# Holding GpSimd's gathers out of TensorE's transposes and Gram products in a DLRM kernel

## The chip, the cores and the metric

The kernel runs on one core of a Trainium2 chip. The metric is the time of one execution on the device, in microseconds (us). Three runs of the kernel before gave 380.87, 382.04 and 382.43 us; the median is 382.04 us.

The engines are TensorE (PE in the profile; PEld is its weight load), VectorE (DVE), ScalarE (ACT), GpSimd (POOL) and SyncE (SP). They run their own instruction streams and meet at semaphores.

## The reference, cut to what matters

For each of 2048 samples, 27 embedding rows of 128 numbers are looked up, all pairs of them are multiplied, and three dense layers follow:

```
e = jnp.stack([tbl_f[ids[:, f]] for f in range(27)], axis=1)       # (2048, 27, 128)
inter = jnp.einsum('bfd,bgd->bfg', e, e)                           # Gram matrix per sample
x = inter.reshape(B, 27 * 27)[:, TRIL_IDX]                         # its 351 pairs below the diagonal
z = jnp.concatenate([bottom, x], axis=1)
h = jnp.concatenate([z, bottom], axis=1)                           # 607 columns
h = relu(h @ W_top1 + b_top1)                                      # 512
h = relu(h @ W_top2 + b_top2)                                      # 256
y = h @ W_top3                                                     # 1
```

(In the source the stack is written out table by table.) Ten of the tables are small (eight of 1000 rows, two of 1250). The others have up to 125,000 rows.

## The kernel before, in words

**Two ways to fetch a row.** The ten small tables are held on chip, and their rows are selected with TensorE: VectorE makes one-hot matrices out of the ids (`one_hot`), and TensorE multiplies them with the table, in a high and a low part (`select`, L389). The other 17 are gathered from HBM: GpSimd issues one indirect DMA for each table and each tile of 128 samples (L359). That makes 16 tiles x 17 = 272 gathers, of 128 rows of 512 bytes each, all in one loop on GpSimd's queue, tile after tile.

**Stages.** The 2048 samples are 8 halves (`h`) of 256, each with two tiles: the even tile 2h and the odd tile 2h+1. TensorE's order in half h is fixed by the code:

1. `select`: from h = 1 on three sets, with 8, 8 and 10 one-hots (26 in a half). In half 0 there are six sets with 50 one-hots in all, because the tables are loaded and split there too.
2. `rows(2h)` (L401): the 17 gathered blocks of the even tile are transposed, in five groups of 3, 3, 4, 3 and 4. Four groups stand behind the second set and one behind the third. Then comes the bottom's transpose.
3. `mlp2(h-2)`, the second dense layer, 24 matmuls (L459 to L461).
4. `products(2h)` (L416): the Gram matrices of the even tile, 128 small matmuls.
5. `mlp3(h-2)`, `rows(2h+1)`, then `mlp1(h-1)`, the first dense layer, 48 matmuls (L442 to L444), then `products(2h+1)`.

Layer 1 stands only in halves 1 to 6 and the parts for h-2 only from half 2 on. What is left of the layers follows the last half.

**Buffers.** `emb` has two slots of one tile (`TILE_SLOTS`). A gather for tile t may start a group as soon as `rows(t-2)` has transposed that group (semaphore `filled`). TensorE waits for the gathers of a group with `gathered`. ScalarE and VectorE copy the transposed rows into `embT`; ScalarE copies the Gram matrices out (`extract`, L683), SyncE stores them to HBM and loads them back as columns of pairs (`load_packs`, L280).

**Semaphores that the change uses.** `onehot_used` counts one-hots that TensorE has consumed (`OH_AT[h]` is the count at the start of half h, so `OH_AT[1]` is 50 and each later half adds 26). `filled` counts finished PSUM banks (`is_filled(engine, "rows", t, g)` waits for group g of tile t). `grammed` counts quarters of `products` (`GRAMS` = 4 in a tile).

Of the kernel before, what the change touches and what calls it, by code (L numbers as in the profile page):

```python
# [34 lines left out]
def dlrm_tower(nc, bottom, ids, sel_ids, gather_tables, select_tables, w_top1, b_top1, w_top2, b_top2, w_top3, out):  # L35
# [20 lines left out]
    for f in range(1, NF):  # L56
        k, g = f * (f - 1) // 2, 0
        while g < f:
            n = min(f - g, P - k % P)
# [10 lines left out]
    NGR = -(-NGA // 4)  # L70
# [5 lines left out]
    for rows in shapes:  # L76
        of_shape = [i for i in range(NSEL) if select_tables[i].shape[0] == rows]
        FOURS += [(of_shape[a:a + 4],) + table_chunks(rows) for a in range(0, len(of_shape), 4)]
    K = FOURS[0][1]
    assert all(k == K for _, k, _ in FOURS) and all(four[-1] - four[0] == len(four) - 1 for four, _, _ in FOURS)  # L80
    CHUNKS = [table_chunks(t.shape[0])[1] for t in select_tables]
    CHUNK_AT = [sum(CHUNKS[:i]) for i in range(NSEL)]

    TWOS = [(four[a:a + 2], k, chunks) for four, k, chunks in FOURS for a in range(0, len(four), 2)]
    TWOS = TWOS[:1] + TWOS[-1:] + TWOS[1:-2] + [([i], k, chunks) for four, k, chunks in TWOS[-2:-1] for i in four]
    TABLE_ORDER = [i for two, _, _ in TWOS for i in two]


    PIECE = BANK // D
    PIECES = [(TABLE_ORDER.index(i), a, min(PIECE, CHUNKS[i] - a)) for two, _, chunks in TWOS for a in range(0, chunks, PIECE) for i in two]  # L90
    SPLIT_BY = [max(p for p, (x, _, _) in enumerate(PIECES) if x == n) + 1 for n in range(NSEL)]
    PIECES_OF = [[p for p, (n, _, _) in enumerate(PIECES) if TABLE_ORDER[n] in two] for two, _, _ in TWOS]
# [3 lines left out]
    OH_AT = [sum(len(one) for one in ONEHOTS[:h]) for h in range(HALVES + 1)]  # L96
    ROW_IDS = sorted({c for _, _, c in FOURS})
    ROW_AT = {c: sum(x for x in ROW_IDS if x < c) for c in ROW_IDS}
    GRAMS = P // QUADS // SPAN
# [64 lines left out]
    with ExitStack() as ctx:  # L164
# [3 lines left out]
        def sem(name):  # L168
            return ctx.enter_context(nc.semaphore(name))
# [74 lines left out]
        onehot_used = sem("onehot_used")  # L244
        filled = sem("filled")
        freed = [sem(f"freed_{b}") for b in range(BANKS)]
        grammed = sem("grammed")
# [15 lines left out]
        def is_filled(eng, *key):  # L263
            eng.wait_ge(filled, fill[key])
# [11 lines left out]
        def load_packs(eng, h, packs, loaded):  # L276

            both = grams[2 * h:2 * h + 2].rearrange("t s f g n -> (t s) f g n")
            for f, g, n, c, k in packs:
                eng.dma_start(packed[k:k + n, c, :].rearrange("k (s n) -> k s n", s=2 * QUADS),  # L280
                              both[:, f, g:g + n, :].rearrange("s k n -> k s n")).then_inc(loaded[c], 16)
# [60 lines left out]
        @block.gpsimd  # L342
        def _(pool):
            for c in ROW_IDS:
                pool.iota(row_id[:, ROW_AT[c]:ROW_AT[c] + c], pattern=[[1, c]], base=0, channel_multiplier=c).then_inc(row_id_ready, 1)
            pool.wait_ge(ident_zeroed, 1)
            pool.affine_select(out=ident[:, :], in_=ident[:, :], compare_op=ALU.not_equal, fill=1.0,
                               base=0, pattern=[[-1, P]], channel_multiplier=1).then_inc(ident_ready, 1)
            pool.wait_ge(ids_loaded[0], 16)
            for t in range(TILES):  # L350
                if t == 2:
                    pool.wait_ge(ids_loaded[1], 16)
                if t == ID_SLOTS:
                    pool.wait_ge(ids_loaded[2], 16)
                for g, features in enumerate(GROUPS):
                    if t >= TILE_SLOTS:
                        is_filled(pool, "rows", t - TILE_SLOTS, g)
                    for f in features:
                        pool.indirect_dma_start(  # L359
                            out=emb[:, t % TILE_SLOTS, f, :], out_offset=None, in_=gather_tables[f],  # L360
                            in_offset=bass.IndirectOffsetOnAxis(ap=ids_all[:, t % ID_SLOTS, f:f + 1].bitcast(U32), axis=0),
                        ).then_inc(gathered[t % TILE_SLOTS][g], 16)
            pool.wait_ge(packed_split, CH * (HALVES - 1))
            pool.wait_ge(stored, 16 * QUADS * TILES)
            load_packs(pool, HALVES - 1, POOL_PACKS, packs_pool)
# [447 lines left out]
```

## Time and profile before

| | |
|---|---|
| median of 3 runs | 382.04 us (380.87 to 382.43) |
| span of the profiled execution | 633.3 us |
| TensorE busy in that span | 402.0 us (63%) |
| GpSimd busy in that span | 262.1 us (41%) |
| mean granted TensorE clock | 0.827 |

The page gives the profiled execution's time as its span alone, 633.3 us. It is 251 us longer than the timed runs, so this profile can't be read as a picture of them without a correction. Durations of single instructions, the order of the work, and stretches without holes can be read directly. The idle time of an engine that the rows put down to "issue" or to "remote" (nothing that the profile knows released it) has to be looked at with care.

### The profile page before, as it was taken

What the parts mean: (1) busy time and instruction counts of PE and PEld (TensorE: products, weight loads), DVE (VectorE), ACT (ScalarE), POOL (GpSimd) and SP (SyncE); (2) the same over time, 40 slices, a digit from 0 to 9 for tenths busy, and PEclk for the clock granted to TensorE, in tenths of its full rate; (3) what the DMA queues carried; (4) which work ended last, traced back from release to release, by engine and by line L of the source; (5) the groups of instructions that cost most, each with busy time, mean ns of one, the idle gap of its engine ahead of it and who ended that gap; (6) DMA issues with size and microseconds to landing.
All of it is one profiled execution on the core that took longest, in us unless ns stands there. A gap on an engine that the chain in (4) does not pass through costs nothing.

```text
span 633.3 us, 10256 instructions
## 1 busy us (share of the span) xinstructions
PE 402.0 (63%) x4321; PEld 374.0 (59%) x4321; DVE 254.0 (40%) x341; ACT 144.4 (23%) x268; POOL 262.1 (41%) x283
## 2 busy tenths in 40 slices
PE   2207655492738928298465956469392892839997
PEld 2206543492727918197464955469381992829986
DVE  3117955191315704074040921338040560407422
ACT  3204722020302213112311123012130221311521
POOL 6761447317370364505463073712646045550010
PEclk9999967597668969599595996769776896959999
DMA  8812652114221232114121241211321132211021
GB/s 200 174 50 77 175 167 77 52 28 135 55 55 40 64 104 65 41 40 128 35 75 28 45 134 47 61 39 36 127 64 53 36 81 84 64 40 39 9 61 9
DMA packets 44889, 45.76 MB, mean 72 GB/s; under 512 B 32720, under 2 KB 35558, under 8 KB 43948
## 3 DMA queue, kind: packets, MB, share of 16 engines
q1 hardware_dynamic: 33646, 26.52, 16.3%
q0 software_dynamic: 8896, 17.89, 10.9%
q10 hardware_dynamic: 2302, 0.70, 0.5%
q8 instruction: 34, 0.56, 0.4%
q14 instruction: 11, 0.09, 0.0%
HBM read 39.52 MB, written 5.55 MB: 71 GB/s over the span
## 4 chain that ended last, share of the span: by engine, by line
PE 50%; issue 20%; another core or an unknown queue 18%; ACT 5%; DVE 4%; DMA 2%; SPq 0%; ACTq 0%; DVEq 0%
PE work L389 21%; PE gram L416 16%; PE work L401 3%; PE work L442 2%; PE work L443 2%; PE work L444 2%; DVE onehot L536 2%; ACT embT L506 2%; ACT embT L675 2%; DMA inter<-in_tbl 1%; PE work L470 1%; DVE tab_lo L521 1%; DMA misc<-in_bottom 1%; PE work L459 1%
## 5 line engine op out<-in xcount | busy, mean ns | idle before, releaser
L359 POOL DMA_INDIRECT emb<-in_tbl,ids_all x272 | 258.2, 949 | 304.9 <-PE work L401 217.7
L536 DVE TENSOR_TENSOR onehot<-ids_bc,row_idf 125x1024 fp32r<-125x1024 int32 (+2 forms) x232 | 199.4, 921 | 94.0 <-PE work L389 60.9
L416 PE MATMUL gram<-embT 128*54 128x52 f32 x2048 | 110.3, 264 | 161.7 <-issue 134.6
L389 PE MATMUL work<-onehot,tab_hi 125*128 125x256 f32 x672 | 172.8, 296 | 51.2 <-DVE onehot L536 26.0
L416 PEld LDWEIGHTS gram<-embT 128*54 128x54 f32 x2048 | 93.9, 179 | 181.5 <-issue 164.2
L389 PE MATMUL work<-onehot,tab_lo 125*128 125x256 f32 x672 | 169.2, 291 | 0.0
L389 PEld LDWEIGHTS work<-onehot,tab_hi 125*128 125x128 f32 x672 | 133.8, 199 | 57.0 <-DVE onehot L536 32.4
L389 PEld LDWEIGHTS work<-onehot,tab_lo 125*128 125x128 f32 x672 | 134.3, 200 | 0.0
L675 ACT COPY embT<-work 128x512 f32<-128x512 f32 (+1 forms) x41 | 30.4, 795 | 163.5 <-PE work L389 98.9
L569 DVE SCALAR_TENSOR_TENSOR x_lo<-work,x_hi 128x512 fp32r<-128x512 f32 x16 | 11.0, 691 | 103.9 <-ACT x_hi L708 72.6
L683 ACT COPY inter<-gram 118x416 f32<-118x416 f32 x64 | 32.3, 506 | 66.5 <-remote 33.6
L506 ACT COPY embT<-work 128x512 f32<-128x512 f32 (+1 forms) x64 | 36.4, 623 | 25.8 <-remote 16.5
L708 ACT ACTIVATE x_hi<-work 128x512 fp32r<-128x512 f32 x14 | 8.4, 597 | 144.7 <-remote 129.9
L442 PE MATMUL work<-x_hi,w_hi 128*128 128x256 f32 (+1 forms) x128 | 36.9, 288 | 0.8 <-DVE x_lo L601 0.8
L606 DVE TENSOR_TENSOR x_lo<-work,x_hi 128x256 fp32r<-128x256 f32 x8 | 3.4, 424 | 84.6 <-ACT x_hi L702 72.8
L443 PE MATMUL work<-x_lo,w_hi 128*128 128x256 f32 (+1 forms) x128 | 36.2, 283 | 0.0
L444 PE MATMUL work<-x_hi,w_lo 128*128 128x256 f32 (+1 forms) x128 | 36.2, 283 | 0.0
L401 PE MATMUL work<-ident,emb 128*128 128x128 f32 x272 | 35.8, 278 | 0.0
L401 PEld LDWEIGHTS work<-ident,emb 128*128 128x128 f32 x272 | 31.1, 145 | 0.9
L506 DVE COPY embT<-work 128x384 f32<-128x384 f32 x16 | 8.9, 559 | 46.1 <-PE work L401 45.0
L442 PEld LDWEIGHTS work<-x_hi,w_hi 128*128 128x128 f32 (+1 forms) x128 | 24.5, 191 | 1.1 <-DVE x_lo L601 1.0
L443 PEld LDWEIGHTS work<-x_lo,w_hi 128*128 128x128 f32 (+1 forms) x128 | 24.5, 192 | 0.0
(56 smaller groups left out, 220.9 us busy)
## 6 DMA issues: line engine op xcount, KB each, us to landing
ids_bc<-in_sel_ids SPq DMA_DIRECT2D x7, 1280.0 KB
grams<-inter SPq DMA_DIRECT2D x64, 84.5 KB
emb<-in_tbl,ids_all POOLq DMA_INDIRECT x272
misc<-in_tbl SPq DMA_DIRECT2D x3, 448.0 KB
inter<-in_tbl SPq DMA_DIRECT2D x3, 448.0 KB
ids_bc<-in_sel_ids SPq DMA_DIRECT2D x4, 256.0 KB, 5.2
misc<-in_bottom SPq DMA_DIRECT2D x8, 128.0 KB
raw_hi<-in_tbl SPq DMA_DIRECT2D x1, 560.0 KB
```

The source lines that it names most:

```text
L359: pool.indirect_dma_start(out=emb[:, t % TILE_SLOTS, f, :], out_offset=None, in_=gather_tables[f], in_offset=bass.IndirectOffsetOnAxis(ap= ...
L389: mm = nc.tensor.matmul(out, part[0:k, CHUNK_AT[f] + c, :], onehot[0:k, at % RING, i * HALF:(i + 1) * HALF], start=(c == 0 and i % 2 == 0 ...
L401: last = nc.tensor.transpose(out[:, j * P:(j + 1) * P], emb[:, t % TILE_SLOTS, f, :], ident[:, :])
L416: last = nc.tensor.matmul(gram[side * SIDE:side * SIDE + TWO * NF, n % 2, q, 0:COLS], two.rearrange("d s f -> d (s f)"), two[:, :, 0:NG], ...
L442: nc.tensor.matmul(out, w1_hi[0:k, c, cols], x_hi[0:k, at, :], start=(n == 0 and m % 2 == 0), stop=False, skip_group_check=True)
L443: nc.tensor.matmul(out, w1_hi[0:k, c, cols], x_lo[0:k, at, :], start=False, stop=False, skip_group_check=True)
L444: last = nc.tensor.matmul(out, w1_lo[0:k, c, cols], x_hi[0:k, at, :], start=False, stop=(n == CH), skip_group_check=True)
L506: copy(embT[:, t % 2, :, f:f + k], bank("rows", t, g)[:, 0:k * P].rearrange("d (f n) -> d n f", n=P)).then_inc(freeing("rows", t, g), 1)
L536: nc.vector.tensor_tensor(onehot[0:k, at % RING, 0:width], ids_bc[0:k, four[0]:four[-1] + 1, :].rearrange("p i n -> p (i n)"), row_idf[0:k ...
L569: nc.vector.scalar_tensor_tensor(out=x_lo[:, at:at + 2, :].rearrange("p m n -> p (m n)"), in0=bank("mlp1", h, b), scalar=0.0, in1=x_hi[:, ...
L675: nc.scalar.copy(embT[:, :, :, f:f + n], bank("select", h, j, b)[:, 0:n * HALF].rearrange("d (f i p) -> d i p f", f=n, p=P)).then_inc(free ...
L683: nc.scalar.copy(inter[0:ROWS, :, u * SPAN:(u + 1) * SPAN], gram[0:ROWS, n % 2, :, 0:COLS].rearrange("f q g -> f g q")).then_inc(extracted, 1)
```

## The change

Before each gather GpSimd now waits for a point of TensorE's program as well. In the table, n is the gather's number within its tile (0 to 16).

| gathers | new wait |
|---|---|
| tile 0 | none |
| tile 1, gather n | one-hot 8 + 2n of half 0 consumed |
| even tile 2h+2, n = 0 to 2 | none |
| n = 3 to 6 | from h = 1 on: 2, 5, 7 and 10 one-hots of the third set of half h consumed |
| n = 7 | bottom's transpose of half h done |
| n = 8, 9 | first and second part of `mlp2(h-2)` done (bottom's transpose for h below 2) |
| n = 10 to 14 | last group of `rows(2h+1)` transposed |
| n = 15, 16 | `products(2h+1)` done |
| odd tile 2h+3, n = 0, 1 | `products(2h+1)` done |
| n = 2 to 16 | one-hot n - 1 of half h+1 consumed |

The old waits stay. No instruction changes its place on any engine.

```diff
+            def behind_even(h, n):
+
+                if 3 <= n < 7 and h:
+                    pool.wait_ge(onehot_used, OH_AT[h + 1] - (10 - (2, 5, 7, 10)[n - 3]))
+                elif n == 7 or n in (8, 9) and h < 2:
+                    is_filled(pool, "bottom", h)
+                elif n in (8, 9):
+                    is_filled(pool, "mlp2", h - 2, n - 8)
+                elif 10 <= n < 15:
+                    is_filled(pool, "rows", 2 * h + 1, NGR - 1)
+                elif n >= 15:
+                    pool.wait_ge(grammed, (2 * h + 2) * GRAMS)
+
+            def behind_odd(h, n):
+
+                if n < 2:
+                    pool.wait_ge(grammed, (2 * h + 2) * GRAMS)
+                else:
+                    pool.wait_ge(onehot_used, OH_AT[h + 1] + n - 1)
+
@@ the loop over tiles t, groups g and the features f of a group @@
                     for f in features:
+                        if t == 1:
+                            pool.wait_ge(onehot_used, 8 + 2 * f)
+                        elif t > 1:
+                            (behind_odd if t % 2 else behind_even)(t // 2 - 1, f)
                         pool.indirect_dma_start(
```

The rows below are GpSimd's queue at the start of tile 2, the kernel before; each name `in_tbl_...` is one of the 17 gathered tables, and the brackets hold the semaphores that the gather waits for.

```order
L359 DMA emb<-in_tbl_26,ids_all 128x128
L359 DMA emb<-in_tbl_2,ids_all 128x128 [waits filled,ids_loaded_second]
L359 DMA emb<-in_tbl_3,ids_all 128x128
L359 DMA emb<-in_tbl_5,ids_all 128x128
L359 DMA emb<-in_tbl_6,ids_all 128x128 [waits filled]
```

In this kernel GpSimd waits once in a group, for the slot; the first row (the last gather of tile 1) waits for nothing.

The next rows are GpSimd's queue in the changed kernel, the last gathers of tile 2 and the first of tile 3.

```order
L384 DMA emb<-in_tbl_22,ids_all 128x128 [waits filled]
L384 DMA emb<-in_tbl_23,ids_all 128x128 [waits filled]
L384 DMA emb<-in_tbl_25,ids_all 128x128 [waits grammed]
L384 DMA emb<-in_tbl_26,ids_all 128x128 [waits grammed]
L384 DMA emb<-in_tbl_2,ids_all 128x128 [waits grammed,filled]
L384 DMA emb<-in_tbl_3,ids_all 128x128 [waits grammed]
L384 DMA emb<-in_tbl_5,ids_all 128x128 [waits onehot_used]
L384 DMA emb<-in_tbl_6,ids_all 128x128 [waits onehot_used,filled]
L384 DMA emb<-in_tbl_8,ids_all 128x128 [waits onehot_used]
```

The order of the tables is the same as before. What is new is that the gathers n = 15 and 16 of the even tile, and with them everything behind them on the queue, stand behind `grammed`, and that from n = 2 of the odd tile on each gather has a wait of its own.

The third place is GpSimd's queue within tile 4 (n = 4 to 8), which stands for every later even tile; first the kernel before.

```order
L359 DMA emb<-in_tbl_8,ids_all 128x128
L359 DMA emb<-in_tbl_10,ids_all 128x128
L359 DMA emb<-in_tbl_13,ids_all 128x128 [waits filled]
L359 DMA emb<-in_tbl_14,ids_all 128x128
L359 DMA emb<-in_tbl_16,ids_all 128x128
```

And the same five gathers in the changed kernel.

```order
L384 DMA emb<-in_tbl_8,ids_all 128x128 [waits onehot_used]
L384 DMA emb<-in_tbl_10,ids_all 128x128 [waits onehot_used]
L384 DMA emb<-in_tbl_13,ids_all 128x128 [waits onehot_used,filled]
L384 DMA emb<-in_tbl_14,ids_all 128x128 [waits filled]
L384 DMA emb<-in_tbl_16,ids_all 128x128 [waits filled]
```

Here one wait for the slot has become five waits, for one-hots of the third set and then for the bottom's transpose.

## Rows read from the trace of the kernel before

**Rows 1.** The page, section 1: span and busy time of each engine.

```profile
span 633.3 us, 10256 instructions
PE 402.0 (63%) x4321; PEld 374.0 (59%) x4321; DVE 254.0 (40%) x341; ACT 144.4 (23%) x268; POOL 262.1 (41%) x283
```

**Rows 2.** Waits: engine, waiting line <- releaser: us in total, times, longest.

```profile
POOL emb L359 <- PE work L401: 217.7, 17, 24.5
PE gram L416 <- issue: 134.6, 121, 12.9
ACT x_hi L708 <- remote: 129.9, 12, 20.1
```

**Rows 3.** Windows: stretch, length, busy us (x instructions) by engine, clock, DMA share, GB/s.

```profile
core 0: us, PE busy (x) PEld busy (x) DVE busy (x) ACT busy (x) POOL busy (x), PEclk, DMA share, GB/s
176.00:192.00 16.00, 4.69 (x30) 2.67 (x30) 0.65 (x1) 0.32 (x1) 11.19 (x12) 0.60 0.21 54
193.70:197.70 4.00, 3.92 (x103) 3.88 (x103) 0.69 (x1) 2.11 (x4) 0.00 (x0) 0.68 0.01 4
197.70:213.30 15.60, 15.60 (x131) 15.60 (x131) 14.42 (x15) 2.01 (x4) 0.00 (x0) 1.00 0.22 44
608.80:633.30 24.50, 20.15 (x161) 19.37 (x161) 6.91 (x14) 3.23 (x8) 3.18 (x4) 1.00 0.20 31
```

**Rows 4.** Timeline around the end of tile 4's gathers: start, us, instruction, idle before.

```profile
191.68 0.60 ACT L708 ACTIVATE x_hi<-work 128x512 fp32r<-128x512 f32 x1 [20.14 <-remote]
193.78 3.92 PE L416 MATMUL gram<-embT 128*54 128x52 f32 x102 [1.17 <-issue]
```

**Rows 5.** Timeline of half 0, VectorE's one-hots.

```profile
26.96 0.69 DVE L536 TENSOR_TENSOR onehot<-ids_bc,row_idf 125x512 fp32r<-125x512 int32 x1 [6.94 <-issue]
34.69 0.69 DVE L536 TENSOR_TENSOR onehot<-ids_bc,row_idf 125x512 fp32r<-125x512 int32 x1 [7.04 <-remote]
45.19 0.69 DVE L536 TENSOR_TENSOR onehot<-ids_bc,row_idf 125x512 fp32r<-125x512 int32 x1 [9.81 <-remote]
...
50.82 2.48 DVE L536 TENSOR_TENSOR onehot<-ids_bc,row_idf 125x512 fp32r<-125x512 int32 x4 [3.75 <-PE work L389]
```

**Rows 6.** Timeline of half 0, its two products.

```profile
90.82 4.79 PE L416 MATMUL gram<-embT 128*54 128x52 f32 x128 [3.50 <-issue]
95.55 2.08 PE L401 MATMUL work<-ident,emb 128*128 128x128 f32 x17
98.42 1.43 PE L416 MATMUL gram<-embT 128*54 128x52 f32 x44 [0.80 <-DVE embT L506]
...
120.90 0.95 ACT L683 COPY inter<-gram 118x416 f32<-118x416 f32 x2 [16.57 <-remote]
```

**Rows 7.** Chain of waits: start of half 1, and half 7: start, us, what.

```profile
123.19 1.89 PE work L389 x9
...
572.31 15.56 PE work L389 x128
587.86 1.50 PE work L401 x13
589.39 5.06 PE work L389 x40
...
597.73 0.12 PE work L460
...
597.97 3.35 PE gram L416 x128
...
602.30 1.93 PE work L401 x17
...
605.36 3.41 PE gram L416 x128
```

**Rows 8.** Timeline of GpSimd: the first gather, and first and last of tile 15.

```profile
2.89 1.18 POOL L359 DMA_INDIRECT emb<-in_tbl,ids_all  x1 [1.43 <-DMA ids_all<-in_ids]
...
543.63 0.95 POOL L359 DMA_INDIRECT emb<-in_tbl,ids_all  x1 [7.66 <-PE work L401]
...
563.64 0.95 POOL L359 DMA_INDIRECT emb<-in_tbl,ids_all  x1 [0.30 <-issue]
```

**Rows 9.** DMA issues: the first ids; last number is us to landing.

```profile
ids_all<-in_ids SPq DMA_DIRECT2D x1, 17.0 KB, 1.9
```

## The prediction

> **What bounds the kernel now.** I read the page's head first [rows 1]: no engine is near full, TensorE is busy 402.0 of 633.3 us, GpSimd 262.1. The span is 251 us longer than the timed median of 382.04 us, so the first question is which idle time belongs to the profiled execution only.
>
> The list of waits [rows 2] answers half of it. TensorE's products (L416) idle 134.6 us for "issue", and ScalarE's relu of layer 1 (L708) idles 129.9 us for "remote": nothing in the program was late there. Windows and timeline show where. From 176 to 192 us, while GpSimd issues 12 gathers, TensorE does 30 matmuls. In the 4 us from 193.7, after the last gather, it does 103 [rows 3]. ScalarE's relu had waited 20.14 us and ran at 191.68 [rows 4]. So in the profiled execution gathers and the other engines' progress nearly exclude each other.
>
> Can that be so in the timed runs? I build the time without such holes. Half 7 has no gathers beside it and shows the stretch undisturbed at clock 1.00: from 572.31 to 608.8 us, 36.5 us [rows 3, 7]. A middle half has layer 1 as well, 48 matmuls at the 0.12 us of one [rows 7], 5.8 us, so 42.3 us. Half 1 lacks the second layer (24 x 0.12 = 2.9) and the third (601.3 to 602.3, 1.0), so 38.4 us. The tail after the last product is 24.5 us [rows 3]. Call P the moment when `products(1)` ends and half 1 begins. TensorE's chain from P is 38.4 + 5 x 42.3 + 36.5 + 24.5 = 310.9 us, so 382.0 leaves P = 71.1 us.
>
> The rows give P on their own. It is 123.2 in the profile [rows 7]. Out go the three holes of VectorE, 6.94 + 7.04 + 9.81 = 23.8 us, and the 3.75 us behind them [rows 5]; and `products(1)`, which begins at 98.42 and takes 4.79 like the one before it, ends at 103.2, so 20.0 us more [rows 6]. That leaves 75.6. Both products at the full clock's 3.35 instead of 4.79 us [rows 6, 7] make it 72.7 us. So a kernel without any hole takes 72.7 + 310.9 = 383.6 us by the trace, and 382.0 is measured. The timed runs are bound by TensorE's own work, and hardly anything of the contention is left in them. (The page gives no time around the span; I take none.)
>
> **GpSimd's chain beside it.** Sixteen intervals from 543.63 to 563.64 us make 1.2506 us for a gather, waits inside included [rows 8]; 34 for a half are 42.5 us, against TensorE's 42.3. From the first gather at 2.9 us, 271 intervals make 338.9; the last then takes 0.95 us and some 1.9 us to land, an estimate from the ids' load, the one landing near it in kind [rows 9]. TensorE needs the last group (13 of 17 transposes into 602.30 to 604.23, so at 603.8) 29.5 us before the end [rows 7]. Sum: 2.9 + 338.9 + 2.9 + 29.5 = 374.2 us. Before the change GpSimd's chain thus has 7.8 us of slack against 382.0, in a kernel where both engines are full.
>
> **The change part by part.** It removes nothing and moves no instruction. It adds waits on GpSimd's queue; behind each of them stand all later gathers, and at the far end TensorE waits for `gathered`.
>
> Tile 1, one-hots 8 to 40: one-hot 40 is ten before the end of the selection, and `rows(1)` comes long after it. In the profile the splits end at 82.7 and `rows(1)` begins at 95.55 [rows 6]. This hold costs nothing by itself, because the next one is later.
>
> Tile 2, n = 10: it waits for the last group of `rows(1)`. Those transposes end at 97.6 and `products(1)` begins at 98.4 and takes 3.4, so the wait ends at P - 4.2 = 66.9 us. A free queue would be there at 2.9 + 44 x 1.25 = 57.9. This hold bites, by 9 us. Five gathers later, n = 15 starts at P + 2.0; its own wait, for `products(1)`, is over by then. The chain from there: 222 intervals (2 + 13 x 17 gathers), 277.6 us, then 2.9 and 29.5 as above: P + 312.0. TensorE's chain is P + 310.9. So GpSimd's slack of 7.8 us becomes -1.1 us, and the kernel ends at 71.1 + 312.0 = 383.1 us.
>
> Later halves: at the start of half 2, GpSimd's n = 15 is at P + 2.0 + 34 x 1.25 = P + 44.5, TensorE at P + 38.4, so GpSimd is 6.1 us behind. It starts one-hot-gated gathers at a step of 1.25 us where TensorE consumes a one-hot every 15.56 / 16 = 0.97 us [rows 7]; it reaches n = 3 of the even tile 33.6 us into the half, when the third set (done at 22.1) is past, and n = 10 at 42.4, when `rows` (31.9) is past. None of these holds bites. The odd tile lands 6.1 + 18 x 1.25 + 2.9 = 31.5 us into the half and TensorE wants its last group at 31.5: a tie, then 0.2 us lost in each half, since 42.5 is above 42.3. That is the 1.1 us again, seen from the other side.
>
> The waits as instructions: a gather with a fulfilled wait starts at the same 1.25 us as one without: four of the sixteen intervals begin a group, whose slot had come free long before [rows 8]. No row shows a gather with two or three semaphores. I take 0 for it; the upper bound is the 0.30 us gap ahead of each gather, for the four double waits in 14 tiles 17 us, far from any row that I have, and so kept for the end of the range only in part.
>
> What the holds save: nothing in the sum. Since GpSimd is full, its gathers go on in `rows` and `products` as before; only their numbers change. This is bounded from below by GpSimd's own chain: no order of holds gets under 374.2 us at this cadence.
>
> A rule speaks against the change. The trace shows 7.8 us of slack ahead of the last group and gathers issued as soon as a slot is free. The Trainium skill, "DMA: Bandwidth & Descriptors", Rules for kernel authors, says to issue a DMA early, compute, and wait for it late, so that its fixed cost overlaps; by it any hold can only lose, and the sum is the 383.1 or worse.
>
> A second rule bears on the gain. While TensorE crawls from 176 to 192 us, the DMA engines are 0.21 busy [rows 3]. The same page, Issuing engines are not separate DMA queues, says that DMAs of all issuing engines run on the same 16 engines and interleave; by it holding gathers would relieve the stores and loads beside them. The trace doesn't bear out that engine time runs short, so by that rule there is little to relieve.
>
> **The rivals.**
>
> B, much slower: in the timed runs a gather costs more than in the trace, by the waits or by itself. Place: the same hold at n = 10 of tile 2, and the odd tile's last group in each half. The cadence before can be at most 7.8 / 272 = 0.029 us above 1.2506, else 382.0 would not be reached; then the chain after the hold is 223 x 0.029 = 6.5 us longer and the kernel ends at 389.6 us. It decides as soon as the cadence is 0.005 higher. For it: GpSimd's chain and TensorE's are so close that either could be the one measured. Against it: P and 310.9 come out at 383.6 without it.
>
> C, faster: part of the contention is in the timed runs, and the holds take gathers off TensorE's products at least where GpSimd has slack. The most it can give is the 7.8 us down to 374.2; half of it gives 378. For it: the holes are large in the trace, and P by rows has an error of a few us. Against: 383.6 without holes leaves no room, and after the first half GpSimd is never early, so a hold moves nothing.
>
> D, no change at all: a gather in the timed runs takes 1.24 us or less. Then GpSimd's chain is P + 309.8 or less, TensorE's stays the longer, and the time is 382.0. For it: the profiled execution adds time everywhere. Nothing speaks against it.
>
> **How the numbers follow.** What a measurement of this kernel can tell from no change is about 0.5%, 1.9 us. My forecast A, GpSimd's chain at 1.2506 us a gather within some hundredths, 382.5 to 385.5, gets 0.42; D 0.22; B, from 386 to 390, 0.20; C, from 375 to 380, 0.16. The predicted time is A's 383.1 us. A's own range is 382 to 385.5. For 8 in 10 the range takes in D, most of B and the upper part of C: 378.5 to 388. Faster by over 0.5%: C, 0.16. Slower by over 0.5%: B and the third of A above 383.9, 0.34. Within: 0.50.
>
> **What would show it right or wrong.** In the profile of the changed kernel the holes should move: TensorE's "issue" idle ahead of L416 falls from 134.6 us to well under half, and selections and layer 1 (L389, L442) get idle of that kind, which they don't have now. GpSimd's gathers should show waits on L416 and L389. The profiled span may fall or rise; it says nothing on the time. In timed runs: if releasing tile 2 and tile 1 alone brings the time back, the hold at n = 10 is the cause; if a kernel with the gathers left out (TensorE not waiting) still takes 382, TensorE's chain is the bound as I say. I am wrong if the changed kernel is clearly faster: then the holes exist in the timed runs, and 310.9 or P is too large by as much.

## The result, and the profile after

The changed kernel takes 388.05 us (median of four runs, 387.4 to 389.84). The kernel before, in the runs beside it and the earlier ones, takes 381.5 us (380.87 to 382.43). The ratio is 1.0165, with a 95% interval from 1.0133 to 1.0198: slower by 1.65%, three times what a measurement of this kernel can tell from no change. The forecast was 383.1 us, 1.1 us more than the median then known; the loss is 6.5 us.

The profiled execution of the changed kernel lasts 388.51 us, 386.7 of it span. So 1.8 us lie around the span. This is the head of its page (engine, busy us, share, count), to be laid beside [rows 1]:

```profile
span 386.7 us, 10317 instructions
PE 345.8 (89%) x4321; PEld 333.1 (86%) x4321; DVE 252.7 (65%) x341; ACT 142.7 (37%) x268; POOL 261.3 (68%) x283
```

TensorE is busy 89% of the span. The holes of the first profile are gone. But they are not gone because of the change: the kernel before, profiled once more, has none either. That is its page's head in the second profile:

```profile
span 379.6 us, 10256 instructions
PE 341.0 (90%) x4321; PEld 329.4 (87%) x4321; DVE 252.6 (67%) x341; ACT 142.5 (38%) x268; POOL 262.3 (69%) x283
```

This second profile (381.46 us, 379.6 of it span) is the one to compare with, and from here on "the kernel before" means it. Against [rows 2] its list of waits says (engine line <- releaser: us in total, times, longest):

```profile
POOL emb L359 <- PE work L401: 4.1, 9, 1.7
PE gram L416 <- issue: 4.0, 2, 3.6
```

TensorE's 134.6 us of "issue" ahead of the products are 4.0 us here, and TensorE doesn't wait for a gather at all. The same list of the changed kernel:

```profile
POOL emb L384 <- PE work L414: 19.8, 49, 1.5
POOL emb L384 <- PE work L426: 9.2, 12, 5.9
PE work L426 <- DMA emb<-in_tbl,ids_all: 5.1, 3, 2.2
```

Two things are new. GpSimd is held: the longest hold is 5.9 us, behind the transposes L426. (A gap of 0.30 us stands ahead of every gather, so the 49 entries behind L414 are mostly that gap; the holds among them are the 1.5 us ones on tile 1.) And TensorE now waits three times for gathers, 5.1 us in all.

The timeline of GpSimd (start, us, instruction, idle before) shows the longest hold, gather n = 10 of tile 2, and the last gather of all:

```profile
68.56 0.94 POOL L384 DMA_INDIRECT emb<-in_tbl,ids_all  x1 [5.89 <-PE work L426]
...
352.44 0.94 POOL L384 DMA_INDIRECT emb<-in_tbl,ids_all  x1 [0.30 <-issue]
```

In the kernel before the last gather starts at

```profile
344.34 0.94 POOL L359 DMA_INDIRECT emb<-in_tbl,ids_all  x1 [0.30 <-issue]
```

So the whole chain ends 8.1 us later. What TensorE makes of it is seen in the chain of waits (start, us, what) at the last two tiles. First the kernel before, which answers to [rows 7]:

```profile
318.63 15.54 PE work L389 x128
...
344.28 3.35 PE gram L416 x128
347.63 0.98 PE work L470 x8
348.61 1.93 PE work L401 x17
350.56 0.66 ACT embT L506
351.23 0.44 issue
351.67 3.41 PE gram L416 x128
```

Seventeen transposes run in one piece. If the last gather lands 3.0 us after its start, as in the rows of the changed kernel below, it has landed at 347.3; TensorE comes to the last group after 13 of 17 transposes, at 350.1. The slack is 2.8 us. Now the changed kernel:

```profile
352.44 2.97 DMA emb<-in_tbl,ids_all
355.41 0.04 issue
355.45 0.67 PE work L426 x4
356.13 0.02 issue
356.15 0.66 ACT embT L531
...
357.16 4.99 PE gram L441 x128
```

Here the last gather's landing is on the chain, and the last four transposes begin on it at 355.45. The last products then take 4.99 us where they took 3.41. The windows of the two (stretch, length, busy by engine, clock, DMA share, GB/s) show at which clock, first the kernel before:

```profile
351.70:355.00 3.30, 3.30 (x128) 3.25 (x128) 0.00 (x0) 1.52 (x3) 0.00 (x0) 1.00 0.02 5
```

Then the changed kernel:

```profile
357.20:362.10 4.90, 4.90 (x129) 4.84 (x129) 0.00 (x0) 1.52 (x3) 0.00 (x0) 0.65 0.01 3
```

The granted clock is 0.65 against 1.00. That is a mean over both levels of the clock, 1.2 and 2.4 GHz, as a narrower window shows:

```profile
357.70:361.10 3.40, 3.40 (x82) 3.40 (x79) 0.00 (x0) 1.01 (x2) 0.00 (x0) 0.50 0.02 5
```

For these 3.4 us it is 0.50, the lower level; just before them and from 361.1 on it is 1.00.

With that the loss between the two profiled executions adds up: the last gather lands 8.1 us later, 2.8 us of that were slack, the last products cost 1.6 us, and the four transposes between them took 0.67 us where their share of the 1.93 is 0.45: 5.3 + 1.6 + 0.2 = 7.1 us, the difference of the spans. (The lower clock is not the main part of the loss: the two timed runs of the changed kernel with the highest mean clock, 0.982, took 387.40 and 387.59 us.)

### The profile page after: what moved, and what is told of

Read it like the earlier page. It is cut to its first block, busy times and chain, and to the rows that moved or that the text cites. A ratio compares the mean times of both kernels' runs of the same rounds, so it can differ in the third digit from the quotient of the medians.

```text
span 386.7 us, 10317 instructions
## 1 busy us (share of the span) xinstructions
PE 345.8 (89%) x4321; PEld 333.1 (86%) x4321; DVE 252.7 (65%) x341; ACT 142.7 (37%) x268; POOL 261.3 (68%) x283
## 4 chain that ended last, share of the span: by engine, by line
PE 78%; DMA 7%; DVE 5%; issue 3%; POOL 3%; ACT 2%; SPq 1%; POOLq 0%
PE work L414 40%; PE gram L441 12%; PE work L426 6%; PE work L467 4%; PE work L468 4%; PE work L469 4%; DMA raw_lo<-in_tbl 3%; DVE onehot L561 3%; POOL emb L384 3%; DMA emb<-in_tbl,ids_all 3%; PE work L484 2%; PE work L486 2%; PE work L485 2%; DVE tab_lo L546 2%; PE work L495 1%
## 5 line engine op out<-in xcount | busy, mean ns | idle before, releaser
L414 PE MATMUL work<-onehot,tab_hi 125*128 125x256 f32 x672 | 171.7, 294 | 23.2 <-ACT tab_hi L672 13.1
L414 PE MATMUL work<-onehot,tab_lo 125*128 125x256 f32 x672 | 167.5, 288 | 0.0
L414 PEld LDWEIGHTS work<-onehot,tab_hi 125*128 125x128 f32 x672 | 132.1, 197 | 30.0 <-issue 16.0
L414 PEld LDWEIGHTS work<-onehot,tab_lo 125*128 125x128 f32 x672 | 132.6, 197 | 0.0
L441 PEld LDWEIGHTS gram<-embT 128*54 128x54 f32 x2048 | 56.3, 136 | 10.2 <-issue 7.6
L441 PE MATMUL gram<-embT 128*54 128x52 f32 x2048 | 58.3, 220 | 7.5 <-issue 4.1
L426 PE MATMUL work<-ident,emb 128*128 128x128 f32 x272 | 36.2, 277 | 5.1 <-DMA emb<-in_tbl,ids_all 5.1
L426 PEld LDWEIGHTS work<-ident,emb 128*128 128x128 f32 x272 | 30.7, 144 | 6.6 <-DMA emb<-in_tbl,ids_all 5.8
L469 PEld LDWEIGHTS work<-x_hi,w_lo 128*128 128x128 f32 (+1 forms) x128 | 24.5, 191 | 0.0
L484 PE MATMUL work<-x_hi,w_hi 128*128 128x256 f32 x64 | 18.7, 293 | 0.0
```

The source lines that it names most:

```text
L414: mm = nc.tensor.matmul(out, part[0:k, CHUNK_AT[f] + c, :], onehot[0:k, at % RING, i * HALF:(i + 1) * HALF], start=(c == 0 and i % 2 == 0 ...
L426: last = nc.tensor.transpose(out[:, j * P:(j + 1) * P], emb[:, t % TILE_SLOTS, f, :], ident[:, :])
L441: last = nc.tensor.matmul(gram[side * SIDE:side * SIDE + TWO * NF, n % 2, q, 0:COLS], two.rearrange("d s f -> d (s f)"), two[:, :, 0:NG], ...
L469: last = nc.tensor.matmul(out, w1_lo[0:k, c, cols], x_hi[0:k, at, :], start=False, stop=(n == CH), skip_group_check=True)
L484: nc.tensor.matmul(out, w2_hi[:, c, cols], x_hi[:, at, :], start=(c == 0), stop=False)
```

## The experiments

The theory after the result, G: GpSimd's chain of gathers has become the bound, only because it is held once, at tile 2 in half 0; no later hold and no wait as such costs anything. The rivals: W, each added wait or the holds of the later halves cost time; C, the gathers do contend with the other engines, and the holds' gain is hidden behind the late chain; H asks whether the holes of the first profile are real. "n = 10" below is always gather 10 of tile 2.

**The kernel before, profiled once more** (no edit).

> The kernel before, profiled once more. Theory H (the holes in the first profile of the kernel before belong to that one execution): the span is 378 to 381 us, TensorE's idle for "issue" ahead of the products is under 15 us, and the profile can be laid beside that of the changed kernel stretch by stretch. Rival (the profiler always makes these holes where gathers run beside the products, and the holds remove them): the span is again near 630 us.

Measured: 381.46 us, span 379.6, 4.0 us of "issue" ahead of the products. H holds, and the profiles of the changed kernel and of the nine other kernels below show no such holes either. What made them in the first profile stays open.

**Tiles 1 to 3 free, the other holds kept.**

```diff
-                        if t == 1:
-                            pool.wait_ge(onehot_used, 8 + 2 * f)
-                        elif t > 1:
+                        if t > 3:
                             (behind_odd if t % 2 else behind_even)(t // 2 - 1, f)
```

> The changed kernel without the new waits on tiles 1, 2 and 3; those on tiles 4 to 15 stay. Theory G (GpSimd's chain of gathers has become the bound because the holds of half 0 start it late): the time comes back nearly to the kernel before, 381.5 to 383.5 us; what is left is one hold at tile 4's gather n = 10 to 15, of about 3 us, of which the chain has most to spare. Rival W (each added wait costs time, or the holds of the later halves do): 387 to 388 us.

Measured: 383.57 us (383.33 to 385.03, 7 runs), ratio 1.0041 (1.0014 to 1.0068). Three quarters of the loss are gone; the time is 0.1 us above the upper end of what I expected. What is left goes with a smaller hold of the same kind in half 1, as expected. The timeline shows its two waits, at n = 10 and n = 15 of tile 4.

```profile
105.13 0.94 POOL L382 DMA_INDIRECT emb<-in_tbl,ids_all  x1 [2.08 <-PE work L424]
113.75 0.94 POOL L382 DMA_INDIRECT emb<-in_tbl,ids_all  x1 [2.68 <-PE gram L439]
```

**Holds on tiles 1 to 3 only.**

```diff
-                        elif t > 1:
+                        elif 1 < t < 4:
                             (behind_odd if t % 2 else behind_even)(t // 2 - 1, f)
```

> The changed kernel with the new waits on tiles 1, 2 and 3 only. Theory G: the whole loss is there, 387.5 to 388.5 us. Rival W: 381.5 to 382.5 us.

Measured: 388.41 us (387.3 to 389.65, 4 runs), ratio 1.0159 (1.0124 to 1.0193). The whole loss is in half 0's holds. With the run above this speaks against W: 12 tiles of waits add nothing to the early ones.

**TensorE's chain alone.** Gathers for 14 of 16 tiles are left out, and TensorE transposes old rows without waiting.

```diff
-            for t in range(TILES):
+            for t in range(TILE_SLOTS):
@@ rows() @@
-                    pe.wait_ge(gathered[t % TILE_SLOTS][g], (t // TILE_SLOTS + 1) * 16 * len(features))
+                    if t < TILE_SLOTS:
+                        pe.wait_ge(gathered[t % TILE_SLOTS][g], 16 * len(features))
```

> The kernel before with gathers for tiles 0 and 1 only; TensorE transposes the same two tiles again for all later ones and doesn't wait for them, so 14 tiles of gathers are left out. This is TensorE's chain alone. Theory G with the halves as the changed kernel's profile shows them (41.1 us, not 42.3): P of 72.2 and 304.5 us behind it, with 1.8 us around the span 378.5 us (376 to 380). If the gathers contend with the other engines in timed runs: clearly less, under 374 us. If my recorded 310.9 us behind P was right: 382 us or more.

Measured: 380.61 us (379.97 to 382.46, 10 runs), ratio 0.9962 (0.9943 to 0.9982). All 238 gathers together cost the kernel before 0.4%, though TensorE waits for none of them. Of my three expected values this is nearest to the first, 0.6 us above its upper end, and far from the one for contention. The rows say so directly. These are windows on the products of tiles 10 and 11 in the kernel before, with GpSimd at work in them (the fifth busy number, 2.44 and 2.71, is POOL):

```profile
262.28:265.63 3.35, 3.35 (x129) 3.29 (x129) 1.09 (x3) 3.10 (x8) 2.44 (x4) 1.00 0.46 167
274.27:277.62 3.35, 3.35 (x129) 3.29 (x129) 1.36 (x3) 2.12 (x4) 2.71 (x3) 1.00 0.24 62
```

The same products without gathers:

```profile
261.40:264.75 3.35, 3.35 (x129) 3.29 (x129) 1.10 (x3) 3.07 (x8) 0.00 (x0) 1.00 0.11 39
273.39:276.74 3.35, 3.35 (x130) 3.29 (x129) 1.36 (x3) 2.12 (x4) 0.00 (x0) 1.00 0.02 5
```

Each window is 3.35 us long, and in each TensorE is busy all of it with the same 129 or 130 matmuls, with three or four gathers beside them or with none. In the products there is nothing for the holds to save; elsewhere it is at most the 0.4%. And in the changed kernel the gathers are in the products all the same, because the chain is late and all its holds have passed:

```profile
264.49:267.85 3.36, 3.36 (x130) 3.30 (x129) 1.14 (x3) 3.07 (x8) 2.45 (x4) 1.00 0.41 145
```

Counted over the products of tiles 2 to 15 in the timelines, the changed kernel has 48 gathers beside them and the kernel before 47.

**One hold, three lengths.** The kernel before with a single wait at n = 10, as in the changed kernel (behind the last group of `rows(1)`), then later (behind `products(1)`), then earlier (behind `products(0)`). The edit of the first; the other two wait for `grammed` at `2 * GRAMS` and at `GRAMS`.

```diff
                     for f in features:
+                        if t == 2 and f == 10:
+                            is_filled(pool, "rows", 1, NGR - 1)
                         pool.indirect_dma_start(
```

> The kernel before with one added wait in all: gather n = 10 of tile 2 waits for the last group of rows(1), as in the changed kernel. Theory G: the last gather starts at 352 us in the profile as in the changed kernel (344.3 in the kernel before), and the time is 387 to 389 us. If the pacing of tile 1 or the number of waits mattered, clearly less: 383 to 385 us.

> The same single wait, released by the end of products(1) instead, some 4.3 us later. Theory G: all later gathers and the end move by as much, last gather at 356 to 357 us, time 391.5 to 393.5 us. A theory in which the loss comes from something else than the start of the chain expects no such step.

> The same single wait, released by the end of products(0), some 2.7 us earlier than in the changed kernel. Theory G: last gather at about 349.7 us, time 384.5 to 386 us.

**Tile 1's pacing alone.**

```diff
                     for f in features:
+                        if t == 1:
+                            pool.wait_ge(onehot_used, 8 + 2 * f)
                         pool.indirect_dma_start(
```

> The kernel before with the pacing of tile 1's gathers only (gather n behind one-hot 8 + 2n), some 5 us in all. The kernel before has GpSimd waits of its own of about 2.6 us that this eats first, and its last gather lands 2.8 us ahead of need. Theory G: last gather near 347 us, time 381.5 to 383 us, no difference that counts. If the slack were smaller than that: 384 to 387 us.

The four of them beside the others (starts in us from the profiled execution, in which half 0 itself took between 71.1 and 74.2 us; median and ratio from the timed runs):

| kernel | n = 10 starts | last gather starts | span | median us | ratio (95%) |
|---|---|---|---|---|---|
| before | 58.55 | 344.34 | 379.6 | 382.08 (22 runs) | |
| tile 1's pacing alone | 61.49 | 346.40 | 379.2 | 383.87 | 1.0058 (1.0040 to 1.0077) |
| one hold, earlier | 68.66 | 353.93 | 386.7 | 387.39 | 1.0129 (1.0095 to 1.0162) |
| changed kernel | 68.56 | 352.44 | 386.7 | 388.05 | 1.0165 (1.0133 to 1.0198) |
| tiles 1 to 3 only | 68.88 | 352.86 | 387.1 | 388.41 | 1.0159 (1.0124 to 1.0193) |
| one hold | 70.21 | 354.64 | 389.0 | 390.08 | 1.0182 (1.0136 to 1.0227) |
| one hold, later | 73.35 | 357.52 | 390.2 | 394.12 | 1.0323 (1.0290 to 1.0355) |

From n = 10 to the last gather it is 283.9 to 285.8 us in every row of the table: the start of the chain sets its end, whatever else waits on the queue. From the start of the last gather to the end of the span it is 32.7 to 32.8 us in four of the seven held kernels (tile 1's pacing, the earlier and the later hold, and tiles 1 to 3 free), 34.2 to 34.4 in the three whose last products ran at the lower clock, and 35.3 in the kernel before. So in every held kernel the end hangs on the last gather, and in the kernel before it does not. One wait is enough for the loss that the changed kernel has with its 230. A later start costs more and an earlier one less, but only roughly in the middle of the table, where the starts lie within 0.3 us of each other; they are of one execution, and the medians of four or more.

All four expectations were set too low. The single hold took 390.08 us, above 387 to 389, and the later one 394.12, above 391.5 to 393.5. The earlier one took 387.39, above 384.5 to 386: in its profile `products(0)` ended at 67.9 us, 2 us later than in the changed kernel, so n = 10 started as late as there. (That execution, 388.56 us, was the slowest of its four, so this explains the miss in part.) And tile 1's pacing alone was to cost nothing that counts (381.5 to 383); it costs 0.58%. In its profile the last gather starts 2.1 us later, and half 0 was 1.9 us earlier, so that TensorE waited 1.3 us for it.

```profile
PE work L403 <- DMA emb<-in_tbl,ids_all: 1.3, 1, 1.3
```

But this execution took 381.01 us, the fastest of eleven and faster than the profile of the kernel before, so it can't show where the median's 0.58% goes. A partial account comes from the profiles of the changed kernel and of the one with tiles 1 to 3 only, where half 0 was slower. Without the hold at n = 10 that gather would have started at 63.0 and 63.9 us there, against 61.5 here and 58.55 in the kernel before: the pacing costs GpSimd 4.4 and 5.4 us by then, and not 2.9. The kernel before loses 1.9 us of that lead to its own waits later on, which leaves 2.5 to 3.5 us against 2.8 of slack, an estimate from these rows, and at most 0.7 of the 1.8 us lost. The rest stays open. Tile 1's pacing by itself costs about a third of what the changed kernel loses. In the changed kernel it is covered by the hold at n = 10: the single hold, without any pacing, is no faster.

**Holds with slack.** The kernel before and the changed kernel, each with 15 instead of 17 gathers in a tile from tile 2 on; two tables are left out and old rows transposed in their place. The same edit to both:

```diff
+SKIPPED = (4, 8)
                     for f in features:
+                        if t > 1 and f in SKIPPED:
+                            continue
@@ rows() @@
-                    pe.wait_ge(gathered[t % TILE_SLOTS][g], (t // TILE_SLOTS + 1) * 16 * len(features))
+                    kept = len([f for f in features if f not in SKIPPED])
+                    pe.wait_ge(gathered[t % TILE_SLOTS][g], 16 * len(features) + t // TILE_SLOTS * 16 * kept)
```

> The kernel before with 15 instead of 17 gathers in each tile from tile 2 on (tables 4 and 8 of the 17 are left out; TensorE transposes old rows in their place). GpSimd's chain is 28 gathers, 35 us, shorter and has slack everywhere. Theory G: TensorE's chain alone, 380 to 381.5 us, as without gathers.

> The changed kernel, all its holds, with the same 15 gathers. Theory G: the holds cost nothing once GpSimd's chain has slack, and gain nothing, since products run in 3.35 us with and without gathers beside them: 380 to 382 us, within 0.3% of the free one. Rival W (the waits cost time wherever they stand): 384 to 387 us. Rival C (contention that the holds take away, hidden so far by the late chain): at least 2 us below the free one.

Measured: free 381.98 us, ratio 0.9995 (0.9973 to 1.0017); held 381.81 us, ratio 0.9989 (0.9970 to 1.0009), 12 runs each. The two agree within 0.2 us. The free one is 0.5 us above what I expected, and no faster than the kernel before: GpSimd's chain, 28 gathers shorter, was not the bound there. The held one really holds now; this is its list of waits:

```profile
POOL emb L387 <- PE work L430: 18.9, 19, 8.8
POOL emb L387 <- PE gram L445: 14.3, 7, 2.7
```

W is out: the same waits, but for those of the two gathers left out, cost nothing where the chain has slack. C is out as well, at the size that I had asked of it (2 us): with slack the holds do move gathers off the products, from 45 to 27 over tiles 2 to 15, and nothing is won. In a window on the products of tile 11 of the held kernel, one gather is left:

```profile
274.75:278.10 3.35, 3.35 (x130) 3.29 (x129) 1.36 (x3) 2.12 (x4) 0.95 (x1) 1.00 0.17 44
```

and again 3.35 us. Nothing in these runs points to a version that beats the kernel before. TensorE's chain alone is 0.4% below it, and GpSimd's last gather lands 2.8 us ahead of need.

## Why the prediction was right or wrong

**That the holes were not in the timed runs: right.** The time without them came out at 383.6 us against 382.04 measured, and TensorE's chain alone takes 380.61. That it came so close is in part luck: the stretch behind P was 4.3 us too long (see below), and the 1.8 us around the span were left out.

**That one hold bites, at n = 10 of tile 2, and no later one: right.** The timeline has the hold; the free-first and only-first kernels put the loss there. Expected was a gather chain later by 8.9 us (353.6 against 344.7 for its landing); it is later by 8.1, and n = 10 itself started 10.0 us later, where I had 9.0.

**That the added waits cost nothing as instructions: right.** From n = 15 of tile 2 to the end 222 intervals take 352.44 - 74.80 = 277.6 us in the changed kernel, which is the predicted number.

**That this costs only 1.1 us: wrong.** The step that failed is the comparison "P + 312.0" against "P + 310.9". Both terms were mis-sized, in opposite directions:

- TensorE's chain behind P is 306.6 us (379.6 - 72.97), not 310.9. A middle half takes 41.0 us, not 42.3. I had added layer 1's 5.8 us to half 7's 36.5. But half 7 contains a wait that a middle half doesn't have: between the transposes and the products TensorE waits for the copies into `embT`, from 604.23 to 605.36 [rows 7]. In a middle half layer 1 stands at that place and covers the copies. In the second profile half 7 takes 36.45 us and the wait 1.14; 36.45 - 1.14 + 5.7 is the 41.0. Over five halves that is 6.5 us. Half 1 was longer than I said, 40.0 against 38.4, and one half by 0.6.
- GpSimd's chain ended P + 314.5 (386.7 - 72.16), not P + 312.0: 0.6 us at the start of n = 15, 0.1 in the last landing, and 1.8 from there to the end, 1.6 of them because the last products ran at the clock of 0.65.

Half 1 shows the same oversight turned round: I took layer 2's 2.9 us out, but layer 2 covers a wait for the copies too, which then lies open ahead of `products(2)`:

```profile
98.35 3.41 PE L416 MATMUL gram<-embT 128*54 128x52 f32 x128 [1.59 <-ACT embT L506]
```

Its first 128 matmuls of the selection also took 16.54 us where 15.54 is usual.

1.1 + 4.3 + 2.5 = 7.9 us; P itself was 0.8 us smaller in the second execution, and 7.1 us is the difference of the spans. Seen from the slack: I had 7.8 us and it was 2.8. Of the 5.0 between them, 2.6 are waits, long gathers and the landing in GpSimd's chain beyond my back-to-back sum, 1.8 lie around the span, where I had put nothing, and 0.6 is the difference of that run to the median.

**P by subtraction hid the error.** I got P as 382.0 - 310.9 = 71.1, so that too much behind P became too little ahead of it, and the total agreed by construction. The second way to P, from the rows, gave 72.7. I took the 1.6 us between them for agreement; they were already more than the 1.1 us which the forecast rested on.

**The rivals.** B, the hold at n = 10 that bites harder, is what happened, with 389.6 us as its price against 388.05 measured; but not by its mechanism, since the cadence of the gathers was 1.25 us. C and D did not happen. The range of 378.5 to 388.0 ends 0.05 us short of the median of 388.05. The chances gave "slower by over 0.5%" 0.34, less than "no change".

**What the profile was to show.** That GpSimd's gathers wait on the one-hots came true, on tile 1. On the products they hardly wait: two entries of 0.3 us, no more than the gap of any gather. The "issue" idle ahead of the products fell from 134.6 to 4.1 us, but it did so in the kernel before as well, so this sign could not tell anything of the change. Holes did not move into selections and layer 1: there are none.

**The rule against this change.** The Trainium skill, "DMA: Bandwidth & Descriptors", Rules for kernel authors, says to issue a DMA early and wait for it late. By that rule the holds could only lose, and the runs agree: none of the held kernels is faster than its free twin by more than the noise, and the chain later by 8 us loses 6.5.

## What to carry to other kernels

When two engines are both full, as here, what counts of a hold is how much later the chain behind it ends, minus that chain's slack (8.1 - 2.8 us here), and a sum for the slack must be good to the microsecond: write each engine's chain as landing time against time of need, and check it at one place in the trace, not by subtraction from the total. A stretch that is composed from another (a half "plus a layer") has to lose the waits which the added work covers. A profile whose span is far from the timed runs should be taken once more before anything is read from its waits.

## What the runs showed of the hardware

The first profile of the kernel before had a span of 633.3 us with TensorE's and ScalarE's progress nearly stopped while gathers ran [rows 3, 4]. Eleven further profiles, one of them of the same kernel, had spans from 378.7 to 390.2 us and none of it. The cause was not found; it belongs to that execution.

The last products ran in 3.41 or in 4.99 us. In the seven held kernels with 17 gathers they came behind a wait of TensorE for the last gather: 4.99 or 5.00 in the changed kernel, the one with tiles 1 to 3 only and the one with a single hold; 3.41 in the other four, among them the one with the single later hold, which waited longest in all:

```profile
PE work L403 <- DMA emb<-in_tbl,ids_all: 7.8, 6, 2.4
```

In the three the granted clock fell to 0.50, the lower level, for 3.4 us within the products, and this cost 1.6 us more than the wait. But the length of the wait doesn't tell the two kinds apart: it was 1.18, 1.14 and 1.46 us there, and 1.20, 1.34, 1.37 and 1.41 us in the four whose clock stayed at 1.00; the wait for the copies that follows was 1.04 or 1.05 us in all seven. That the waits bring the lower clock on is not shown, and what decides was not tried.
